# FFN updates gathered onto x in token order, and the MLP's input normalized between the last rows of the triangular system

**Trace summary.** How to read it: one execution, slowest core, us unless ns; L and a number is a source line. 1 busy time by engine, 2 the same in 40 slices (tenths; PEclk the granted TensorE clock), 3 DMA queues, 4 the chain that set the end, 5 groups by cost and what they waited for, 6 DMA issues and landing times.

```text
span 2112.0 us, 23513 instructions; the slowest of 8 cores (2097.6 to 2112.0 us)
## 1 busy us (share of the span) xinstructions
PE 1708.1 (81%) x8306; PEld 806.9 (38%) x8306; DVE 895.6 (42%) x1708; ACT 689.6 (33%) x1045; POOL 183.6 (9%) x263
## 2 busy tenths in 40 slices
PE   2999997822999935698999999938996999159997
PEld 1444443311444412244554444423442444134443
DVE  4788885775211124336443332252222344812222
ACT  5788883247222213310323221131110000631112
POOL 2122121112000020000000000000000001110002
PEclk9999999875999976899999999959998999579998
DMA  9866762591743396100010010820015225164445
GB/s 269 244 211 214 223 222 41 101 175 42 238 76 70 62 188 175 29 1 1 1 41 30 11 40 1 160 59 1 1 24 96 41 40 91 47 222 80 80 80 80
DMA packets 69233, 201.13 MB, mean 95 GB/s; under 512 B 4448, under 2 KB 4496, under 8 KB 69120
## 3 DMA queue, kind: packets, MB, share of 16 engines
q0 software_dynamic: 39776, 90.56, 24.3%
q1 hardware_dynamic: 29344, 109.08, 15.8%
HBM read 228.96 MB, written 33.59 MB: 124 GB/s over the span
## 4 chain that ended last, share of the span: by engine, by line
PE 76%; DMA 8%; DVE 7%; issue 4%; ACT 2%; DVEq 1%; another core or an unknown queue 1%; POOL 0%; SPq 0%; ACTq 0%; POOLq 0%
PE v_h2ps L854 10%; PE v_h1ps L842 10%; PE yps L458 10%; PE mlp_a L1516 5%; PE mlp_a L1523 5%; PE ab_bank L1342 5%; PE ab_bank L1380 3%; PE ab_bank L1236 3%; PE qps L479 3%; PE mlp_a L1533 3%; PE ab_bank L1286 3%; PE mlp_r L1533 3%; PE ab_bank L1293 3%; PE ab_big L1267 3%; PE ab_bank L1355 2%
## 5 line engine op out<-in xcount | busy, mean ns | idle before, releaser
L458 PE MATMUL yps<-ring,diag 128*128 128x512 f32 x512 | 225.2, 598 | 11.8 <-POOL diag L354 11.8
L842 PE MATMUL v_h1ps<-m_sel_fm,m_w 128*128 128x512 bf16 x1024 | 222.3, 379 | 0.0
L854 PE MATMUL v_h2ps<-m_w,m_h1q 128*128 128x512 bf16 x1024 | 222.3, 379 | 0.0
L798 ACT ACTIVATE m_h1q<-v_h1ps,fb_s 128x512 bf16<-128x512 f32 x128 | 87.9, 688 | 294.3 <-PE v_h1ps L842 294.3
L776 DVE TENSOR_TENSOR m_acc<-v_h2ps,m_acc 128x512 f32<-128x512 f32 x96 | 66.4, 691 | 265.1 <-PE v_h2ps L854 265.1
L527 DVE SCALAR_TENSOR_TENSOR scr_v<-ring,wvs_bc 128x1024 bf16<-128x1024 f32 x128 | 152.6, 1211 | 0.6 <-issue 0.6
L854 PEld LDWEIGHTS v_h2ps<-m_w,m_h1q 128*128 128x128 bf16 x1024 | 100.2, 98 | 120.9
L842 PEld LDWEIGHTS v_h1ps<-m_sel_fm,m_w 128*128 128x128 bf16 x1024 | 100.2, 98 | 120.3
L458 PEld LDWEIGHTS yps<-ring,diag 128*128 128x128 f32 x512 | 96.8, 192 | 128.0 <-issue 128.0
L1516 PE MATMUL mlp_a<-xln_fm,wg_buf 128*128 128x512 bf16 x512 | 115.9, 388 | 23.8 <-DMA wd_buf<-b_down 15.1
L1493 ACT ACTIVATE gate_prod<-mlp_a 128x512 bf16<-128x512 f32 x64 | 38.2, 597 | 290.1 <-PE mlp_a L1516 290.1
(11 more groups left out here) (254 smaller groups left out, 2250.9 us busy)
## 6 DMA issues: line engine op xcount, KB each, us to landing
ring<-x_all SPq DMA_DIRECT2D x64, 1024.0 KB, 6.4
m_w<-fW POOLq DMA_DIRECT2D x16, 2048.0 KB, 13.8
x_tok<-x_all POOLq DMA_DIRECT2D x16, 512.0 KB, 7.7
y_dram<-x_tok SPq DMA_DIRECT2D x4, 2048.0 KB, 21.9
x_tok<-y_dram SPq DMA_DIRECT2D x8, 1024.0 KB, 25.4
x_tok<-y_dram SPq DMA_DIRECT2D x16, 512.0 KB, 4.5
x_tok<-y_dram POOLq DMA_DIRECT2D x16, 512.0 KB, 5.5
out<-x_tok SPq DMA_DIRECT2D x4, 2048.0 KB, 20.2
```

The lines of the kernel that those rows point to most:

```text
L458: ii = t.matmul(yps[tt % 2][:, h * 512:(h + 1) * 512], lhsT=diag_of(n), rhs=x_tile(n)[:, h * 512:(h + 1) * 512], start=(n % B == 0), stop= ...
L842: ii = t.matmul(h1ps[n % 4][:, :], lhsT=w1[:, dt * D + ft * P:dt * D + (ft + 1) * P], rhs=sel_fm[:, dt * D + h * 512:dt * D + (h + 1) * 51 ...
L854: ii = t.matmul(h2ps[m % 4][:, :], lhsT=h1q[:, ff * D + rt * P:ff * D + (rt + 1) * P], rhs=w2[:, ff * D + h * 512:ff * D + (h + 1) * 512], ...
```

**Timings so far.**

- median of 3 runs: 2115.13 us (2112.94 to 2122.37)
- the profiled execution: 2113.55 us; span 2112.0 us on the slowest core, 2097.6 to 2112.0 us over the cores
- PE, PEld: 1708.1 us (81%), 806.9 us (38%)
- DVE, ACT, POOL: 895.6 us (42%), 689.6 us (33%), 183.6 us (9%)
- chain that ended last: PE 76%, DMA 8%, DVE 7%, issue 4%, ACT 2%

**Reference program.**

```python
x = x + attn_a(layernorm(x), Wq, Wk, Wv)
x = x + ffn(layernorm(x), w_router, W1, b1, W2, b2)
x = x + attn_b(layernorm(x), ...)
x = x + ffn(layernorm(x), w_router, W1, b1, W2, b2)

def ffn(h):                      # half of the tokens go through the FFN
    scores = einsum('bsd,d->bs', h, w_router)
    top_scores, top_idx = top_k(scores, S // 2)
    sel = take_along_axis(h, top_idx)
    y = gelu(sel @ W1 + b1) @ W2 + b2
    return h.at[top_idx].add(sigmoid(top_scores) * y)

def attn_b(x):
    h = rmsnorm(x, norm1_w)
    q, k, v, beta = h @ Wq, normalize(h @ Wk), ema_scan(h @ Wv), sigmoid(h @ beta_w + beta_b)
    x = x + delta_scan(q, k, v, beta) @ Wo   # S += b (v - S k) k^T; o = S q
    h2 = rmsnorm(x, norm2_w)
    return x + (silu(h2 @ w_gate) * (h2 @ w_up)) @ w_down
```

**Change tried.**

- The selected tokens are compacted in token order instead of rank order: the rank only gives a flag per token, and two small matmuls (within a tile, and over earlier tiles) turn flags into positions. This is done in both FFNs.
- In the first FFN each 128-row block of updates is stored to `upd_dram`; row 0 of that is zero. An indirect DMA per token tile gathers its updates and adds them onto `x_tok` in SBUF (a token that was not selected takes row 0). The first four tiles' statistics are taken in the FFN's last evictions.
- x is stored to `y_dram` from SBUF at the start of attention B; the loads of `bwo` and `bwq`, which take the room of x, wait for that. The loads of `bwv` and of the small vectors are issued ahead of the gathers, behind `bwk`. In attention B the statistics of groups 1 and 2 stand before the evictions of tiles 4 to 7.
- The MLP's tiles 0 to 13 are normalized, transposed and evicted between rows 12 to 15 of the triangular system, tiles 14 and 15 at the start of the MLP. The norm's weights are multiplied in at the eviction, and the scaling of the gate and up weights goes. The MLP waits for gate, up and down weights one by one, each where it is first used.
- Buffers move to make room: `xln_fm`, `wu_buf`, and the second FFN's; its first W2 quarter is loaded earlier.

```diff
+    xfm16 = at_kib('xln_fm', (P, ND * T), BF16, 98)
     wg_buf = at_kib('wg_buf', (P, ND * D), BF16, 66)
     xb16 = at_kib('gate_prod', (P, 8192), BF16, 82)
-    wu_buf = at_kib('wu_buf', (P, ND * D), BF16, 98)
+    wu_buf = at_kib('wu_buf', (P, ND * D), BF16, 16)
     wd_buf = at_kib('wd_buf', (P, ND * D), BF16, 0)
-    rot_ = at_kib('rot', (P, 2 * D), BF16, 116)
-    xln_rot = [rot_[:, 0:D], rot_[:, D:2 * D]]
     dot_scr = at_kib('dot_scr', (P, 2 * D), BF16, 116)
-    r_bc = at_kib('r_bc', (P, D), F32, 120)
-    b2_bc = at_kib('b2_bc', (P, D), F32, 124)
+    m_rot = [at_kib('m_rot0', (P, D), BF16, 32), at_kib('m_rot1', (P, D), BF16, 134.25)]
...
+    def norm_stats(v, j):
+        v.wait_ge(sem(f'ab_xin{j}'), at(f'ab_xin{j}', 32))
+        for tt in (2 * j, 2 * j + 1):
+            v.bn_stats(bn12[:, 12 * tt:12 * tt + 6], x_tok[:, tt * D:tt * D + 512])
+            v.bn_stats(bn12[:, 12 * tt + 6:12 * tt + 12], x_tok[:, tt * D + 512:(tt + 1) * D])
...
-            g.wait_ge(sem(V + 'xst'), at(V + 'xst', 64))
-            for rt in range(8):
-                g.wait_ge(sem(V + 'fin'), at(V + 'fin', rt + 1))
-                g.indirect_dma_start(out=dst_ap, out_offset=bass.IndirectOffsetOnAxis(idx_sel[:, rt:rt + 1], axis=0),
-                                     in_=acc[:, rt * D:(rt + 1) * D], in_offset=None, bounds_check=bc2_reg, oob_is_err=True,
-                                     compute_op=ALU.add).then_inc(sem(V + 'sadd'), 16)
-            if inv == 0:
+                g.dma_start(out=n1w, in_=wD['b_n1']).then_inc(sem('ab_vecs'), 16)
+                g.dma_start(out=n2w, in_=wD['b_n2']).then_inc(sem('ab_vecs'), 16)
+                g.dma_start(out=alph, in_=wD['b_alpha']).then_inc(sem('ab_vecs'), 16)
+                g.dma_start(out=btw, in_=wD['b_betaw']).then_inc(sem('ab_vecs'), 16)
+                g.dma_start(out=swv_tmp[0:1, 0:1], in_=wD['b_betab']).then_inc(sem('ab_vecs'), 16)
                 g.dma_start(out=bwv[:, :].rearrange('p (k n) -> p k n', k=ND), in_=wD['bWv'].rearrange('(k p) n -> p k n', p=P)).then_inc(sem('ab_wv_ld'), 16)
+                g.wait_ge(sem('zrow'), at('zrow', 16))
+                g.wait_ge(sem(V + 'gidx'), at(V + 'gidx', 4))
+                for tt in range(NT):
+                    if tt < 8:
+                        g.wait_ge(sem(V + f'upd{tt % 2}'), at(V + f'upd{tt % 2}', 16 * (tt // 2 + 1)))
+                        g.wait_ge(sem(V + 'xln'), at(V + 'xln', tt + 1))
+                    if tt == 8:
+                        g.wait_ge(sem(V + 'xln'), at(V + 'xln', NT))
+                    g.indirect_dma_start(out=x_tok[:, tt * D:(tt + 1) * D], out_offset=None, in_=upd_dram.ap()[0:1 + P * min(tt + 1, 8), :],
+                                         in_offset=bass.IndirectOffsetOnAxis(idx_add[:, tt:tt + 1], axis=0), bounds_check=bcz_reg,
+                                         oob_is_err=True, compute_op=ALU.add).then_inc(sem(f'ab_xin{tt // 2}'), 16)
...
+            if inv == 0:
+                for rt in range(8):
+                    s.wait_ge(sem(V + 'fin'), at(V + 'fin', rt + 1))
+                    if rt >= 2:
+                        s.wait_ge(sem(V + f'upd{rt % 2}'), at(V + f'upd{rt % 2}', 16 * (rt // 2)))
+                    s.dma_start(out=upd_dram.ap()[1 + rt * P:1 + (rt + 1) * P, :], in_=acc[:, rt * D:(rt + 1) * D]).then_inc(sem(V + f'upd{rt % 2}'), 16)
...
-                v.tensor_tensor(out=m_red[:, cols], in0=m_red[:, cols], in1=m_a2[:, cols], op=ALU.subtract)
+                v.scalar_tensor_tensor(out=m_flag[:, cols], in0=m_red[:, cols], scalar=-(T // 2), in1=m_nb[:, cols], op0=ALU.add, op1=ALU.is_lt)
                 v.drain()
-                v.tensor_tensor(out=idx_tok[:, cols], in0=m_red[:, cols], in1=cS['nlater'][:, cols], op=ALU.add).then_inc(sem(V + 'idx'), 1)
+                n = min(hi + 1, NT) - lo - 1
+                v.tensor_tensor_scan(out=m_cum[:, lo + 1:lo + 1 + n], data0=cS['ones32'][:, 0:n], data1=m_flag[:, lo:lo + n],
+                                     initial=m_cum[:, lo:lo + 1], op0=ALU.mult, op1=ALU.add).then_inc(sem(V + 'flag'), 1)
+                v.scalar_tensor_tensor(out=m_nb[:, cols], in0=m_flag[:, cols], scalar=0.0, in1=cS['tokbig'][:, cols], op0=ALU.is_equal, op1=ALU.mult)
+
+            def place(g):
+                cols = slice(4 * g, 4 * g + 4)
+                v.wait_ge(sem(V + 'pos'), at(V + 'pos', g + 1))
+                v.drain()
+                v.tensor_tensor(out=idx_tok[:, cols], in0=pos[:, cols], in1=m_nb[:, cols], op=ALU.add).then_inc(sem(V + 'idx'), 1)
+                if inv == 0:
+                    v.scalar_tensor_tensor(out=idx_add[:, cols], in0=pos[:, cols], scalar=1.0, in1=m_flag[:, cols],
+                                           op0=ALU.add, op1=ALU.mult).then_inc(sem(V + 'gidx'), 1)
...
+                if inv == 0 and m in (60, 62):
+                    norm_stats(v, (m - 60) // 2)
+            if inv == 0:
+                norm_group_roots(v, 0)
+                norm_scales(v, 0)
...
+            def positions(g):
+                t.wait_ge(sem(V + 'flag'), at(V + 'flag', g + 1))
+                t.matmul(pos[:, 4 * g:4 * g + 4], lhsT=cS['mask_jlt'][:, :], rhs=m_flag[:, 4 * g:4 * g + 4], start=True, stop=False)
+                t.matmul(pos[:, 4 * g:4 * g + 4], lhsT=cS['ones32'][:, :], rhs=m_cum[:, 4 * g:4 * g + 4],
+                         start=False, stop=True).then_inc(sem(V + 'pos'), 1)
...
+    def m_group_sums(v, lo, hi):
         v.drain()
-        v.tensor_copy(buf[0:1, 0:1], buf[0:1, 0:1]).then_inc(sem(done), 1)
+        for tt in range(lo, hi):
+            v.bn_aggr(ag2[:, 2 * tt:2 * tt + 2], bn12[:, 12 * tt:12 * tt + 12])
+        v.drain()
+        v.tensor_tensor(out=ab_ms[:, lo:hi], in0=ag2[:, 2 * lo:2 * hi:2], in1=ag2[:, 2 * lo:2 * hi:2], op=ALU.mult)
+        v.drain()
+        v.scalar_tensor_tensor(out=ab_ms[:, lo:hi], in0=ag2[:, 2 * lo + 1:2 * hi:2], scalar=1e-06, in1=ab_ms[:, lo:hi],
+                               op0=ALU.add, op1=ALU.add)
+        v.drain()
+        v.reciprocal(out=ab_ms[:, lo:hi], in_=ab_ms[:, lo:hi]).then_inc(sem('ab_m_ms'), 1)
...
+    def m_normalize(s, tt):
+        if tt >= 2:
+            s.wait_ge(sem('ab_m_htr'), at('ab_m_htr', tt - 1))
+        s.activation(out=m_rot[tt % 2][:, :], in_=x_tok[:, tt * D:(tt + 1) * D], func=AF.Identity,
+                     scale=ab_rstd[:, tt:tt + 1]).then_inc(sem('ab_m_hem'), 1)
+
+    def m_transpose(t, tt):
+        t.wait_ge(sem('ab_m_hem'), at('ab_m_hem', tt + 1))
+        if tt >= 2:
+            t.wait_ge(sem('ab_m_hev'), at('ab_m_hev', tt - 1))
+        for dt in range(ND):
+            ii = t.transpose(out=mtr[tt % 2][:, dt * P:(dt + 1) * P], in_=m_rot[tt % 2][:, dt * P:(dt + 1) * P],
+                             identity=cS['ident16'][:, :])
+        ii.then_inc(sem('ab_m_htr'), 1)
+
+    def m_evict(v, tt):
+        v.wait_ge(sem('ab_m_htr'), at('ab_m_htr', tt + 1))
+        v.tensor_tensor(out=xfm16[:, :].rearrange('p (dt t) -> p dt t', dt=ND)[:, :, tt * P:(tt + 1) * P],
+                        in0=mtr[tt % 2][:, :].rearrange('p (dt t) -> p dt t', dt=ND),
+                        in1=n2w.unsqueeze(2).to_broadcast([P, ND, P]), op=ALU.mult).then_inc(sem('ab_m_hev'), 1)
...
+        M_TILES = {12: ((), (0, 1)), 13: ((2, 3), (4, 5)), 14: ((6, 7), (8, 9)), 15: ((10, 11), (12, 13))}
+
+        M_GROUP = {7: (0, 8), 11: (8, 12), 13: (12, 14), 14: (14, 15), 15: (15, 16)}
...
-            s.wait_ge(sem('v0_sadd'), at('v0_sadd', 128))
             xv_ = x_tok[:, :].rearrange('p (tt d) -> p tt d', tt=NT)
             yv_ = y_dram.ap().rearrange('(tt p) d -> p tt d', p=P)
-            for j in range(8):
-                s.dma_start(out=xv_[:, 2 * j:2 * j + 2, :], in_=yv_[:, 2 * j:2 * j + 2, :]).then_inc(sem(V + f'xin{j}'), 16)
+            for j in range(4):
+                for k in (2 * j, 2 * j + 1):
+                    s.wait_ge(sem(V + f'xin{k}'), at(V + f'xin{k}', 32))
+                s.dma_start(out=yv_[:, 4 * j:4 * j + 4, :], in_=xv_[:, 4 * j:4 * j + 4, :]).then_inc(sem(V + f'xst{j}'), 16)
+            for j in range(4):
+                s.wait_ge(sem(V + f'xst{j}'), at(V + f'xst{j}', 16))
...
+            h_evict(0)
+            h_evict(1)
+            h_evict(2)
+            h_evict(3)
+            for g in range(1, 4):
+                norm_group(g)
+                if g >= 2:
+                    for tt in range(4 * g - 4, 4 * g):
+                        h_evict(tt)
+            for tt in range(12, NT):
...
+                for tt in M_TILES.get(i, ((), ()))[0]:
+                    m_transpose(t, tt)
...
                 u_solve(i)
+                if i == 12:
+                    t.wait_ge(sem(V + 'tev0'), at(V + 'tev0', total(V + 'tev0')))
+                    t.wait_ge(sem(V + 'tev1'), at(V + 'tev1', total(V + 'tev1')))
+                for tt in M_TILES.get(i, ((), ()))[1]:
+                    m_transpose(t, tt)
...
-                scale_rows_by(v, wg_buf, n2w, ND, D, V + f'wgs{fh}')
```

(121 more changed lines are left out.)

205 lines of the change are left out of this document (100 added, 105 removed).

**Effect.** Faster: a run takes 4.7% less time than it did.

The changed kernel takes 2018.36 us (median of 4 runs; the profiled execution 2015.21 us), against 2114.98 us for the kernel before measured with it: a ratio of 0.9532, 95% interval 0.9501 to 0.9563. One of the four executions, 2117.4 us, had cores 4 to 7 at a lower granted clock (0.88 against 0.93) and does not count in the ratio. The forecast was 2025 us, 1998 to 2065.

The account below looks back on a forecast made before the run. TensorE was taken as the limit inside the stages (81% of the span), with the change acting between them. 2115 - 53 - 30 - 15 + 8 = 2025 us, range 1998 to 2065.

Parts of the forecast that it names:

- the first seam: Between FFN matmuls and attention B: scatter-add and reload go, gathers onto x, v phase from 921.20 to near 868, 53 us saved.
- the MLP's input: Between the last triangular row and the first gate matmul: fourteen of sixteen tile rounds move between the rows, 30 us saved.
- transposes between the rows: In the triangular system: in-order TensorE still waits for some of the fourteen moved rounds, an estimated 24 us given back.
- the k phase: Attention B, matmuls forming k: statistics run ahead of the evictions, cutting 113 us to perhaps 90.
- the earlier k matmul: Start of attention B: with gathers queued behind two 2 MB weight loads, first k matmul near 780 instead of 807.86.
- The wait for the down weights: In the MLP: the 15.1 us wait goes, since these weights are wanted only after gate and up matmuls; 15 saved.
- The routers' extra steps: Both routers' ranking chains: position matmuls and extra small operations add about 4 us each, 8 lost.
- The strongest way to a slower kernel: Gathers of about 10 us each on one queue, last near 920, transposes stall TensorE: about 2130; slower 0.03.
- its second half: In the FFN's last evictions: eviction 60 waits too, and the gains there become a loss of about 30.

**Why the prediction was right, and which of its terms were not.**

The time was right: 2025 us were forecast and 2018 measured (ratio 0.953, interval 0.950 to 0.956). That it came out so close is luck: two wrong terms offset each other, the first seam with 35 us instead of 53 and the MLP's input with 52 instead of 30.

**The main cause of the gain is the MLP's input.** Between the last matmul of the triangular system and the first gate matmul there were 56.4 us on core 5, and there are 0.3 now; the rows of the system grew by 4.0 us, which leaves 52, the largest part of the 97 us that the kernel gained (the average of the eight cores gives the same 52). The forecast had 30. It saw the right mechanism and mis-sized one term: it charged 24 us for transposes between the rows and for TensorE's waits there, and 4.0 were measured. Two facts of the trace make them cheap. Between the rows TensorE runs at its full granted clock (1.00 from 1290 to 1345 us on core 5, busy for 53.4 of the 55 us), where a tile's eight transposes take 0.45 us, not 1.03 us as behind the rows, at a granted clock of 0.50. And TensorE hardly waited for them: these are all its waits on core 5 from 1285 to 1345 us in the changed kernel, the one for a normalized tile being 0.3 us (us in total, times, longest):

```profile
PE ab_bank L1525 <- DVE x_tok L1255: 1.2, 1, 1.2
PE ab_mtr L1021 <- ACT m_rot L1013: 0.3, 1, 0.3
```

Fourteen tiles at 0.45 us are 6.3 us, a little more than the 4.0 that the stretch grew by.

With all tiles put back behind the last row and the rest of the change kept, the gap was 22.7 us and the kernel 17 us slower (ratio 0.961, its interval touching the whole change's). Hiding therefore made 22.4 of the 56.1 us, and the shorter serial path 33.7. Before, 7.9 us were the last row's eviction, all statistics and the first normalization, 40.7 us sixteen strict rounds of about 2.55 us, in which each tile's transposes waited for the eviction of the tile before, and 7.3 us the scaling of the weights. With the tiles put back, but two buffers and one eviction a tile, the first transposes came 0.2 us behind the last row's last matmul, and a tile took 1.42 us (22.7 us for sixteen). So by the traces some 8 us came from the statistics taken earlier, 18 from the shorter rounds and 7 from the scaling that is gone; no run undid one of these three alone.

**The first seam gave 35 us, not 53, and in the main not for the reason given.** It runs from the FFN's first matmul to attention B's first v matmul, 382.2 us before and 346.8 now (median of eight cores). The forecast let the gathers bring the first k matmul from 808 to 780 and the new order shorten the k phase from 113 to 90. The k phase was right (88). The first k matmul came at 799. What the forecast mis-sized is the time until the gathers' data is there. They were taken to run while the FFN finishes, behind two weight loads; in the trace the 16 DMA engines are busy throughout from about 740 on, when those loads, issued at 732.5 and 736.1, are under way:

```profile
745.00:760.00 15.00, 14.49 (x68) 6.37 (x65) 4.15 (x6) 3.44 (x3) 4.84 (x3) 1.00 1.06 216
760.00:775.00 15.00, 0.00 (x0) 0.00 (x0) 0.00 (x0) 0.00 (x0) 4.65 (x3) 0.59 1.03 211
775.00:790.00 15.00, 0.00 (x0) 0.00 (x0) 7.63 (x19) 3.79 (x4) 0.00 (x0) 0.50 0.94 213
790.00:805.00 15.00, 9.73 (x48) 5.10 (x48) 8.20 (x15) 6.03 (x5) 12.02 (x8) 0.55 0.96 253
805.00:820.00 15.00, 8.02 (x41) 3.88 (x40) 5.66 (x20) 7.59 (x10) 4.54 (x4) 0.77 1.04 251
```

These are windows of the changed kernel on core 5: busy time and count of PE, PEld, DVE, ACT and POOL, then the granted clock, the DMA share and GB/s. The share is about 1 in every one of them, and from 760 to 775 no matmul and no VectorE work runs at all. A 512 KB update store, issued by SyncE, takes 9.69 us in this backlog and a gather 23.72 us. The Trainium skill, "DMA: Bandwidth & Descriptors", section "Issuing engines are not separate DMA queues", says that transfers issued by the different engines share the same 16 DMA engines and interleave; this trace agrees, in that store's 9.69 us beside GpSimd's weight load, which was issued at 736.1 and landed 37.9 us later. Three runs separate this from a rival, that VectorE's work among the FFN's last evictions holds the stores and gathers back: taking the first statistics out of the FFN's evictions sent the last store 14 us and the last gather 8 us sooner and gained nothing (ratio 0.955 against 0.953); issuing the 2 MB load of the v weights behind the gathers gained 10.8 us (ratio 0.948) and brought the first k matmul to 784.8, near the forecast's 780; both together gained no more (0.950).

**What made those 35 us, as the change was built, is the order, not the gather.** The kernel before with attention B's new order alone, scatter-add and reload kept, was 34 us faster (ratio 0.984) and had the seam within 1 us of the whole change. Its k phase fell from 113.1 to 79.3 us on core 5: TensorE idled 22.4 us less, most of it waits for a tile that ScalarE normalized just ahead of its transposes, and the same 482 matmuls ran 11.4 us faster, at a granted clock of 0.92 instead of 0.82. Medians over the eight cores, in us from the FFN's first matmul:

| kernel | to the first k matmul | k phase | whole seam | ratio |
|---|---|---|---|---|
| before | 270.1 | 110.9 | 382.2 | 1 |
| before, with the new order alone | 270.1 | 78.4 | 347.8 | 0.984 |
| changed, scatter-add and reload put back | 270.5 | 78.5 | 349.3 | 0.957 |
| changed | 260.5 | 86.4 | 346.8 | 0.953 |
| changed, v weights loaded behind the gathers | 246.3 | 88.7 | 336.3 | 0.948 |
| the same, and first statistics behind the FFN | 247.5 | 87.7 | 334.3 | 0.950 |

The gather starts the k phase 10 us sooner than the reload does, but 8 us are given back inside it: VectorE takes the statistics of tiles 8 to 11 ahead of the evictions of tiles 4 to 7, and so waits for the twelfth gather (19.52 us of the chain, up to 819.7) while TensorE stands. As placed, the gather is worth 2.5 us of the seam, and 8.5 us of the kernel with intervals that touch. That is not all it can give. The third and the last row of the table differ only in gather against scatter-add and reload, with the stores that belong to each: both load the v weights behind these transfers and take all statistics behind the FFN. There the gather is worth 15 us of the seam and 16 of the kernel, with intervals apart (0.9473 to 0.9519 and 0.9549 to 0.9595). The change took most of it back by moving the load of the v weights, which stood behind the scatter-adds before, ahead of the gathers. The forecast had both causes in one term, 28 us for the earlier k matmul and 23 for the k phase; the gather gave 10 of the first, and the order alone gave 34 in the second.

**The wait for the down weights** was sized from the 15.1 us that TensorE waited for them in the kernel before, and the MLP's stretch fell by 15.7 us. That the later wait is the cause was read from the traces (the wait of 15.1 us is no longer there); no run undid it alone.

**The routers' extra steps** were put at 8 us. The averages over cores give 0.9 us up to the first FFN's first matmul and 2.5 from the MLP's end: about 3 at most. The 0.9 is within what two executions differ by (the kernel with the new order alone, unchanged up to there, has 2.3 more than the kernel before); the 2.5 stands in every run that keeps the token-order compaction (320.8 to 321.4 us, against 318.6 and 318.2 without), but that stretch also has the second FFN's moved buffers.

The strongest way to a slower kernel, gathers of 10 us each, did not occur: sixteen were issued from 748 on and had landed by 837 (where the store of the last tiles is issued), 5.6 us each on average, in a backlog; the forecast had them landed by 815. But its second half did: behind eviction 60 of the FFN, VectorE waited 24 us for a gather, and the evictions after it came that much later. With the statistics taken out of the evictions the kernel was no faster, so this cost nothing here.

**What to carry to other kernels.**

Before a round trip through DRAM is replaced, look at the DMA share of that stretch. Here, at a share of 1, stores and gathers issued 8 to 14 us sooner brought nothing, while moving a 2 MB load that was not needed yet behind them gained 10.5 us of the seam. Compare the new transfers with the old ones at the same place of the other loads, or the load's price hides the gain: 2.5 us against 15 here. When several engines hand tiles to each other in a fixed program order, try that order in the unchanged kernel first; here moving statistics, normalizations and transposes ahead gave a third of the whole gain. Small work of a serial tail fits between the rows of a dependent loop nearly for free when the loop keeps TensorE at its full clock and the other engines have room (with the tiles in, VectorE was busy 33.3 and ScalarE 24.2 of 55 us).

**What the runs showed of the hardware that was not expected.**

The same eight 128x128 transposes took 1.03 us behind the last row (granted clock 0.50, TensorE's 1.2 GHz) and 0.45 us between the rows (1.00, its 2.4 GHz). Before, the clock was granted at 0.65 over the 7.9 us that follow the last row, in which TensorE did nothing, and at 0.50 over the next 40.0 us, in which it was busy 16.2 us. The Trainium skill, "TensorE: Matmul & The Clock Gate", section "What's actually happening", says that the array's clock is passed on at half or at full rate by how busy it has been; these rows agree. The transposes moved out of the sparse stretch into the dense one were paid at less than half their price.

An accumulating gather of 128 rows of 4 KB costs GpSimd the same issue time as the accumulating scatter before it, 1558 and 1551 ns.
